# Table maximum of layer 2 moved from GpSimd to TensorE and VectorE

### What is the reference?

```python
# layer 1
h = x @ W
e = leaky_relu(s1[:, :, None] + s2[:, None, :], 0.2)   # s1 = h @ a1, s2 = h @ a2
x1 = layernorm(x + elu(softmax(where(adj > 0, e, -9e15)) @ h))
# layer 2, per head
xp = x1 @ W[h]
e = leaky_relu(e_src[:, None] + e_dst[None, :], 0.2)    # e_src = xp @ a_src, e_dst = xp @ a_dst
e = e + softplus(beta) * log(adj + 1e-6)
out = softmax(where(adj > 0, e, min)) @ xp
y = layernorm(x1 + concat(out over heads) @ W_out.T)
```

### What was edited?

The row maximum m8 is now written to 8 spare columns of e_pad (64 to 71), and the transpose of e_pad, which makes the row terms for layer 2, brings it along as rows 64 to 71. VectorE takes the maximum along these rows (`table_max` on VectorE), and a matmul spreads the result to all partitions (`spread_m8`). GpSimd has no reduction any more. The transposed row terms and M8 lie in XT, where they lay in HH and in SBUF; so the waits that guard the two banks change too. VectorE makes the row maximum inside the three-part split of the column sum, and makes the tables after `front_terms`; in the last step of layer 1 and in batch 0 of layer 2 the order of the engines' work is changed to fit.

```diff
@@ -91,6 +90,7 @@
         edes = sb("edes", [P, NT, NH])
         e_pad = sb("e_pad", [P, P])
         e_s = e_pad[:, 0:NT * H].rearrange("p (h t) -> p t h", h=H)
+        m8 = e_pad[:, NT * H:NT * H + H]
 
         csum3 = sb("csum3", [P, NH, VW, 3], BF16)
         csr = sb("csr", [1, D])
...
@@ -102,8 +102,7 @@
         edp = sb("edp", [P, NT, H])
         esm = sb("esm", [P, NT, H])
         Dexp = sb("Dexp", [P, NT, H])
-        m8 = sb("m8", [P, H])
-        M8 = sb("M8", [P, H])
+        m8T = sb("m8T", [P, 1])
         lp = sb("lp", [P, 1])
         tiny = sb("tiny", [P, 8])
         stats = sb("stats", [P, NT, 6])
...
@@ -175,6 +173,8 @@
         OUT = ctx.enter_context(nc.psum_tensor("OUT", [P, 3, 512], F32))
         cs0_ps = HH[0:1, 2, 260:388]
         cs1_ps = HH[0:1, 2, 300:428]
+        es_ps_t = XT[:, 512:512 + P]
+        M8 = XT[:, P:P + H]
 
         acc = [OUT[:, 0:2, :], HH[:, 0:2, :]]
         OPb = [HH[:, 2, :], OUT[:, 2, :]]
...
@@ -412,21 +413,9 @@
             pool.wait_ge(set_lnk, 5)
             pool.memset(csum3[0:1, :, VW - 1, 0], float(N)).then_inc(pad_ok, 1)
 
-            def table_max(b):
-
-                pool.wait_ge(ed_mx, b + 1)
-                if not is_first(b):
-                    pool.wait_ge(edp_ok, b)
-                pool.tensor_tensor(idle_m[:], lneps[:, 0:1], lneps[:, 0:1], ALU.add)
-                pool.partition_all_reduce(M8[:], m8[:], P, RMAX).then_inc(ed_gmx, 1)
-
             def step(b, q, _):
-                if is_last(b):
-                    table_max(b - 2)
                 if not is_first(b):
                     rsqrt_shift(b - 1)
-                if not before(b, 2) and not is_last(b):
-                    table_max(b - 2)
             l0_steps(pool, step)
 
 
...
@@ -460,12 +449,8 @@
                 for h in range(H):
                     values(b, h)
                     if is_first(b):
-                        if h == 1:
-                            table_max(BS - 2)
                         if h == T_FINISH:
                             rsqrt_shift(BS - 1)
-                        if h == H - 2:
-                            table_max(BS - 1)
                     elif h == H - 1:
                         rsqrt(b - 1)
             l1_batch(0)
...
@@ -546,7 +531,7 @@
                 act.wait_ge(es_ps, b + 1)
                 if not is_first(b):
                     act.wait_ge(es_st, b * 16)
-                a.activation(es_row[:], HH[0:NT * H, 0, 0:P], ACT.Copy).then_inc(es_ok, 1)
+                a.activation(es_row[:], es_ps_t[0:NT * H], ACT.Copy).then_inc(es_ok, 1)
 
             def normalise(b, q):
 
...
@@ -730,10 +715,13 @@
                 dve.wait_ge(pad_ok, 1)
                 v.tensor_scalar(emptyb[0:1, :], OUT[0:1, 0:2, :].rearrange("p k n -> p (k n)"), 0.0, EDGE, ALU.is_equal, ALU.mult).then_inc(empty_ok, 1)
 
-            def three_parts(links, src, rest, hi, mid, lo):
+            def three_parts(links, src, rest, hi, mid, lo, after_hi=None):
 
                 links.link(v.tensor_copy(hi, src))
-                links.link(v.tensor_tensor(rest, src, hi, ALU.subtract))
+                first_rest = v.tensor_tensor(rest, src, hi, ALU.subtract)
+                if after_hi:
+                    after_hi()
+                links.link(first_rest)
                 links.link(v.tensor_copy(mid, rest))
                 return v.tensor_tensor(lo, rest, mid, ALU.subtract)
 
...
@@ -842,28 +830,31 @@
                     for k, o in enumerate((edes[:, t0:t1, bass.ds(b * H, H)], e_s[:, t0:t1, :])):
                         v.tensor_copy(o if t0 else o.rearrange("p (k t) h -> p k t h", k=2),
                                       hv[..., D + k * H:D + (k + 1) * H])
+                edn = edes[:, :, bass.ds(b * H, H)].rearrange("p t e -> p e t")
                 if is_first(b):
                     dve.wait_ge(pad_ok, 2)
                 c3 = [csum3[0:1, bass.ds(b * H, H), KW:VW - 1, k] for k in range(3)]
                 three_parts(pl, cs1_ps.rearrange("o (h f) -> o h f", h=H),
-                            csr[:].rearrange("o (h f) -> o h f", h=H), *c3).then_inc(ed_ok, 1)
-                edn = edes[:, :, bass.ds(b * H, H)].rearrange("p t e -> p e t")
-                if not is_first(b):
-                    dve.wait_ge(ed_gmx, b)
-                v.tensor_copy(idle_v[:], lneps[:, 0:1])
-                v.tensor_reduce(m8[:], edn, AX.X, ALU.max).then_inc(ed_mx, 1)
+                            csr[:].rearrange("o (h f) -> o h f", h=H), *c3,
+                            lambda: v.tensor_reduce(m8, edn, AX.X, ALU.max)).then_inc(ed_ok, 1)
                 v.tensor_scalar(
 cmps[:, bass.ds(b * H, H), 0, :], edn, STEEP, None, ALU.mult)
                 v.tensor_scalar(cmps[:, bass.ds(b * H, H), 1, :], edn, -1.0, None, ALU.mult).then_inc(cmp_ok, 1)
                 pl.end()
 
+            def table_max(b):
+
+                dve.wait_ge(es_ps, b + 1)
+                v.tensor_reduce(m8T[NT * H:NT * H + H, :], es_ps_t[NT * H:NT * H + H], AX.X, ALU.max)\
+                 .then_inc(ed_mx, 1)
+
             def tables(b):
 
                 dve.wait_ge(ed_gmx, b + 1)
                 if not is_first(b):
                     dve.wait_ge(bexp_ok, b)
                 bh = bass.ds(b * H, H)
-                mb = M8[:].unsqueeze(1).to_broadcast([P, NT, H])
+                mb = M8.unsqueeze(1).to_broadcast([P, NT, H])
                 gl.begin(b)
                 v.tensor_tensor(edp[:], edes[:, :, bh], mb, ALU.subtract)
                 gl.link(v.tensor_tensor(esm[:], e_s, mb, ALU.add))
...
@@ -874,10 +865,12 @@
                 if is_last(b):
                     finish(b - 1, 1 - q, half + q - 1)
                     proj(b - 2)
+                    table_max(b - 2)
+                    compare(0, 0)
                     tables(b - 2)
-                    compare(0, 0)
                     compare(0, 1)
                     proj(b - 1)
+                    table_max(b - 1)
                     dve.wait_ge(out_ps, BS)
                     mask(0, 0)
                     divide(b, q)
...
@@ -894,9 +887,11 @@
                 if ahead:
                     front_max(b + 2)
                 if not before(b, 2):
-                    tables(b - 2)
+                    table_max(b - 2)
                 if ahead:
                     front_terms(b + 2)
+                if not before(b, 2):
+                    tables(b - 2)
                 divide(b, q)
 
             def compare(b, h):
...
@@ -1046,7 +1043,7 @@
                 if not is_first(b):
                     pe.wait_ge(h_ok, b)
                 if not before(b, 4):
-                    pe.wait_ge(es_ok, b - 3)
+                    pe.wait_ge(xp_ok, b - 3)
                 mm(cs0_ps, csx[q][:], W0[:, 0:D], start=True, stop=True)
                 for t in range(NT):
                     last = mm(tile(t, HH, D + 2), xT[:, t * P:(t + 1) * P], W0[:], start=True, stop=True)
...
@@ -1061,6 +1058,9 @@
             def spread_s1(b):
 
                 pe.wait_ge(s1_ok, b + 1)
+                if not before(b, 4):
+                    pe.wait_ge(es_ok, b - 3)
+                    pe.wait_ge(edp_ok, b - 3)
                 for t in range(NT):
                     last = nc.tensor.transpose(XT[:, t * P:(t + 1) * P],
                                                s1p[:, t:t + 1].to_broadcast([P, P]), ident[:])
...
@@ -1100,9 +1100,14 @@
 
             def transpose_es(b):
                 pe.wait_ge(ed_ok, b + 1)
-                pe.wait_ge(xp_ok, b + 1)
-                nc.tensor.transpose(HH[:, 0, 0:P], e_pad[:], ident[:])\
+                nc.tensor.transpose(es_ps_t, e_pad[:], ident[:])\
                   .then_inc(es_ps, 1)
+
+            def spread_m8(b):
+
+                pe.wait_ge(ed_mx, b + 1)
+                mm(M8, m8T[:].to_broadcast([P, P]), ident[:, NT * H:NT * H + H], start=True, stop=True)\
+                  .then_inc(ed_gmx, 1)
 
             def step(b, q, half):
 
...
@@ -1110,18 +1115,22 @@
                     products(b, q, 0, 1)
                     transpose_x1(b - 2, BS)
                     products(b, q, 1, 2)
-                    pe.wait_ge(es_ok, b - 2)
                     proj(b - 2, BS)
                     products(b, q, 2, 3)
                     transpose_es(b - 2)
-                    products(b, q, 3, PE_LAST)
+                    products(b, q, 3, 4)
+                    spread_m8(b - 2)
+                    products(b, q, 4, PE_LAST)
+                    pe.wait_ge(es_ok, b - 1)
+                    pe.wait_ge(edp_ok, b - 1)
                     transpose_x1(b - 1, BS)
-                    products(b, q, PE_LAST, NT - 1)
-                    pe.wait_ge(es_ok, b - 1)
+                    products(b, q, PE_LAST, PE_LAST + 1)
+                    pe.wait_ge(xp_ok, b - 1)
                     proj(b - 1, BS)
-
+                    products(b, q, PE_LAST + 1, NT - 1)
+                    transpose_es(b - 1)
                     products(b, q, NT - 1, NT)
```

(17 more changed lines are left out.)

### What did one profiled run look like?

How to read it: one execution, slowest core, us unless ns; L and a number is a source line. 1 busy time by engine, 2 the same in 40 slices (tenths; PEclk the granted TensorE clock), 3 DMA queues, 4 the chain that set the end, 5 groups by cost and what they waited for, 6 DMA issues and landing times.

```text
span 772.0 us, 25095 instructions
## 1 busy us (share of the span) xinstructions
PE 611.3 (79%) x10724; PEld 583.6 (76%) x10724; DVE 595.4 (77%) x991; ACT 565.3 (73%) x666; POOL 352.3 (46%) x279
## 2 busy tenths in 40 slices
PE   4558896887879627858599799699898897998983
PEld 3448896787868527857589699699798897997982
DVE  3765775855758423896499999999999999999963
ACT  2736955673756329757999999889899799799800
POOL 5000212402134021291567576667676676676800
PEclk9879999999999777879899999899899899899997
DMA  6600020230301411203322322423324214224020
GB/s 233 166 0 1 6 79 24 63 82 2 82 13 47 125 44 37 106 24 119 110 73 97 116 94 87 133 84 125 103 88 139 82 66 138 86 87 138 3 58 27
DMA packets 57065, 61.46 MB, mean 80 GB/s; under 512 B 5760, under 2 KB 47744, under 8 KB 56960
## 3 DMA queue, kind: packets, MB, share of 16 engines
q1 hardware_dynamic: 39200, 50.90, 20.2%
q10 hardware_dynamic: 17760, 8.95, 4.3%
HBM read 50.66 MB, written 8.65 MB: 77 GB/s over the span
## 4 chain that ended last, share of the span: by engine, by line
PE 30%; DVE 24%; issue 22%; POOL 11%; ACT 10%; DMA 1%; DVEq 1%; POOLq 0%; SPq 0%; ACTq 0%
DVE C L910 7%; PE HH L1200 7%; DVE Hm L920 7%; PE OUT L1200 5%; ACT Pt L527 5%; PE HH L1202 4%; PE OUT L1202 3%; DVE Sb L947 2%; POOL V L455 2%; DVE yout L980 2%; ACT x1b L558 2%; POOL V L456 2%; POOL rstd L407 2%; PE OUT L1080 2%; PE HH L1052 2%
## 5 line engine op out<-in xcount | busy, mean ns | idle before, releaser
L576 ACT ACTIVATE C<-srow,cmpq 128x1024 uint8<-128x1024 f32 x363 | 378.9, 1137 | 0.7 <-ACT es_row L549 0.7
L455 POOL TENSOR_TENSOR V<-V 128x272 f32<-128x272 f32 x64 | 151.4, 2365 | 5.0
L1200 PE MATMUL HH<-V,Hm 128*128 128x102 bf16 x2048 | 152.5, 220 | 0.0
L920 DVE SCALAR_TENSOR_TENSOR Hm<-C,Gt 128x2048 int32<-128x2048 int32 x64 | 146.4, 2288 | 0.0
L1080 PE MATMUL OUT<-hA,Pt 128*128 128x129 f32 x1024 | 132.7, 284 | 12.3 <-DVE hp L812 12.2
L1200 PE MATMUL OUT<-V,Hm 128*128 128x102 bf16 x2048 | 142.4, 212 | 0.0
L1080 PEld LDWEIGHTS OUT<-hA,Pt 128*128 128x128 f32 x1024 | 126.2, 200 | 13.9 <-issue 11.9
L910 DVE TENSOR_SCALAR C<-srow,cmpq 128x1024 uint8<-128x1024 f32 x149 | 133.0, 938 | 0.0
L1200 PEld LDWEIGHTS HH<-V,Hm 128*128 128x128 fp8e4 x2048 | 120.5, 103 | 0.0
L1200 PEld LDWEIGHTS OUT<-V,Hm 128*128 128x128 fp8e4 x2048 | 112.1, 98 | 0.1
L1202 PE MATMUL HH<-V,GtN 128*128 128x51 bf16 x2048 | 101.2, 191 | 5.6 <-issue 5.6
(11 more groups left out here) (150 smaller groups left out, 778.8 us busy)
## 6 DMA issues: line engine op xcount, KB each, us to landing
srow<-es_scratch SPq DMA_DIRECT2D x64, 512.0 KB, 3.9
xin<-in_x_dram SPq DMA_DIRECT2D x8, 512.0 KB, 6.1
Pt<-in_adj_dram SPq DMA_DIRECT2D x8, 512.0 KB, 5.6
xres<-in_x_dram SPq DMA_DIRECT2D x8, 512.0 KB, 5.4
xres<-x_scratch ACTq DMA_DIRECT2D x8, 512.0 KB, 7.1
out_dram<-yout ACTq DMA_DIRECT2D x8, 512.0 KB, 4.6
x_scratch<-x1b SPq DMA_DIRECT2D x7, 512.0 KB, 3.7
cmpq<-cmps SPq DMA_DIRECT2D x16, 32.0 KB, 3.8
```

Of the source, the lines that this page charges most:

```text
L455: vl.link(pool.tensor_tensor(w[:, :, 1], w[:, :, 0], hi[:, :, 0], ALU.subtract))
L576: last = a.activation(C[h % NC][:, c, :], srow[h % 4][:], ACT.Sigmoid, scale=STEEP, bias=cmpq[h // 4][:, h % 4, 0, c:c + 1])
L920: v.scalar_tensor_tensor(Hm[h % 2][:].rearrange("p t n -> p (t n)").bitcast(I32), C[h % NC][:].rearrange("p t n -> p (t n)").bitcast(I32), ...
L1200: mm(o, Hm[h % 2][:, c, t * P:(t + 1) * P], hi[:, c, :], start=False, stop=False)
```

### What were the times without the change?

| | |
|---|---|
| median of 3 runs | 777.02 us (773.74 to 777.74) |
| the profiled execution, its own time | 773.87 us |
| its span | 772.0 us |
| PE busy | 611.3 us, 79% |
| DVE busy | 595.4 us, 77% |
| ACT busy | 565.3 us, 73% |
| POOL busy | 352.3 us, 46% |
| mean granted TensorE clock | 0.911 of full speed |

### What was predicted before the run?

The prediction put GpSimd's reduction on the chain of layer 1's 32.2 us steps, and the hand-over and layer 2's first batch behind reductions. Its terms, 15, 18 and 12 us, made 45 us: 777 becomes 732 us, range 710 to 752 us.

### What happened to the run time?

Run time went down by 3.0%.

The kernel after takes 751.62 us against 775.38 us for the kernel before (medians of 4 runs each): the ratio is 0.9695, with a 95% interval of 0.9669 to 0.9721. That is 23.8 us less. The time lies just inside the range that was given, at its upper edge, and the gain is about half of the 45 us that were forecast. The profiled execution has a span of 748.8 us, 23.2 us less than before.

A forecast was written before the change was run, and what follows sets the result against it.

The forecast's parts named there:

- 15 us in the repeated steps of layer 1: Layer 1, five steps with a table: TensorE's 3.0 us wait ahead of front, for ScalarE's es_row copy, goes; 15 us.
- 18 us at the hand-over from layer 1 to layer 2: Between the layers: 18 of TensorE's 22.5 us of waiting, for the division and x1b behind reductions, go.
- 12 us in the first batch of layer 2: First batch of layer 2: two reductions hold GpSimd's values and VectorE's tables; 12 us for both, an estimate.
- GpSimd changes its code on both sides of a reduction: GpSimd's all-reduce: 0.40 us of execution follows 5.8 us of idle; the instruction behind waits 8.2 us more.
- GpSimd on the chain of each step: Layer 1's 32.2 us steps: GpSimd's reduction stands on the chain; VectorE waits for M, 13.9 us in four steps.
- The way to the other side: New XT waits hold every spread until VectorE's tables are done, moving the ring back 3 to 5 us per step; 783 us; chance of slower 0.04.

### Why was the prediction right in direction, with nearly twice the measured gain?

The prediction said that taking the maximum over partitions from GpSimd would make the kernel 45 us faster, in three terms: 15 us in the repeated steps of layer 1, 18 us at the hand-over from layer 1 to layer 2, and 12 us in the first batch of layer 2. Measured were 23.8 us (751.62 for 775.38 us, ratio 0.9695, interval 0.9669 to 0.9721). The time lies 0.4 us inside a range of 710 to 752 us; that is owed to the width of the range, as the first term was almost wholly wrong.

**The main cause of the gain.** GpSimd no longer holds up its other work at the hand-over and behind it. The rsqrt that the last layer norms of layer 1 need (it begins with nmean), and behind it the values of layer 2, queued behind the reductions. A reduction of 0.4 us had 5.8 to 8.6 us of idle time of GpSimd ahead of it there, and 6.8 to 8.2 us behind it where GpSimd had work ready. For batch 6, the statistics that VectorE hands over (mv) and the nmean of GpSimd, in the kernel before:

```profile
265.20 0.63 DVE L797 BATCH_NORM_AGGREGATE mv<-stats 128x2 f32<-128x6 f32 x8
...
276.76 0.40 POOL L421 PARTITION_ALL_REDUCE M<-m  x1 [6.12 <-issue]
284.30 0.20 POOL L405 TENSOR_TENSOR nmean<-zeros,mv 128x8 f32<-128x8 f32 x1 [7.15 <-issue]
```

and in the kernel after:

```profile
257.67 0.63 DVE L785 BATCH_NORM_AGGREGATE mv<-stats 128x2 f32<-128x6 f32 x8
...
258.38 0.20 POOL L406 TENSOR_TENSOR nmean<-zeros,mv 128x8 f32<-128x8 f32 x1 [10.28 <-DVE mv L785]
```

So nmean came 18.5 us behind the statistics, and comes 0.1 us behind them now. With four idle reductions put back at the places of the last four batches alone, read by nobody, it is 18.6 us again, TensorE's wait for the normalised output (x1b) goes from 3.4 back to 16.1 us, and the kernel takes 766.5 us: about three quarters of the gain are lost. With the reductions of the four repeated steps put back instead, tables waiting for them, it took 753.2 us against 751.6 us. In three of these four steps the idle time behind the reduction fell where GpSimd had to wait for VectorE's statistics anyway, 15.8 us; only in one did nmean come late, by about 7 us.

That GpSimd changes its code on both sides of a reduction, as the prediction put it, is not shown directly: the profile calls the idle time issue, and whether the time ahead of a reduction is already work of the reduction stays open. The Trainium skill, GPSIMD Engine Reference, section Instruction dispatch, says that the first call of a freshly loaded kernel pays a load of about 6 us with no visible instruction in the profile. The trace of the kernel before agrees with that in size for the time ahead of a reduction, 5.7 to 6.1 us in layer 1, but for 8.6 us at one place in layer 2; the second idle time, behind a reduction, of 6.8 to 8.2 us, is not in that sentence.

**The rest of the gain** fits waits for the maximum itself. VectorE's wait of 4.2 us for that of batch 6 in layer 2 is gone, and the idle reductions do not bring it back. At the hand-over VectorE had waited 6.5 and 6.6 us for two maxima, which are 0.5 us and nothing now, and TensorE's wait for the division of batch 6 fell from 8.3 to 1.8 us, beside a new one of 2.4 us; this was read from the traces. The two causes overlap at the hand-over, where ScalarE makes the tables ahead of x1b, and no run brings back the waits for the maximum without occupying GpSimd. Nor was the new order of the engines' work in the last step tried by itself.

**The term that failed: 15 us in the repeated steps.** The prediction took 3.0 us a step from TensorE's wait ahead of front, the projection of the input of the next batch but one, because the trace gave es_row, ScalarE's copy of the row terms out of the PSUM tile that front writes, as what ended the wait. It counted five steps, where the row of the trace has four waits, 12.0 us in all. The steps went from 32.2 to 31.9 us only. The wait had two holders that ended almost together. The trace of the kernel before shows it in the timeline of ACT and in the waits of TensorE's weight loads, which the prediction didn't use:

```profile
151.07 1.03 ACT L501 ACTIVATE xT<-XT 128x1024 f32<-128x1024 f32 x1
151.98 0.21 ACT L501 ACTIVATION_READ_ACCUMULATOR xT<-XT 128x1 f32 x1
152.07 0.27 ACT L549 ACTIVATE es_row<-HH 64x128 f32<-64x128 f32 x1
...
PEld HH L1050 <- ACT xT L501: 12.6, 4, 3.3
```

ScalarE copies xT, the transposed input that front multiplies, and right behind it es_row. The change took away es_row, and front began 1.17 us behind the start of the copy of xT instead of 1.41 us, as soon as xT was there: 0.24 us won in each of the four steps. With the copy of xT moved ahead as well, the kernel took 735.6 us and a step 27.5 us; with that move alone, in the kernel before, 765.8 us and 30.4 us. So the change is worth next to nothing a step as it was made, and 2.9 us a step once xT doesn't hold front. That this is near the forecast 3.0 us is in part luck: 1.7 us of it are the wait that was forecast, and most of the rest is one step in four in which GpSimd's rsqrt stood late behind a reduction.

The prediction also put GpSimd on the chain of each step, as VectorE waits for the maximum, 13.9 us in four steps, and as the instruction behind a reduction waits 8.2 us. The row of 8.2 us is of layer 2; in the repeated steps GpSimd's next instruction was late behind one reduction of four. VectorE's wait for the maximum did go, but in its place VectorE waits longer for front, 15.1 us in four steps for 12.2 us, and 7.4 us for the spread of front's maximum, where it did not wait before.

Behind the wait the clock added to the loss. In the kernel after, the granted clock of TensorE was 0.50 of full speed (1.2 GHz) in the 4.1 us behind a wait of 3.15 us, and with the copy of xT moved ahead it was 1.00 over four steps. The Trainium skill, TensorE: Matmul & The Clock Gate, section What's actually happening, says that the default state is throttled and activity releases it; these rows agree. The change did not lessen this loss: the 16 matmuls of front took 2.05, 2.69, 3.60 and 3.56 us in the four steps before, and 3.71, 3.84, 3.67 and 3.24 us after, 2.6 us more in all, which is more than the 0.24 us a step that front began earlier.

**The hand-over: 18 us forecast, 14.6 us measured.** The first mask of layer 2 (VectorE's instruction that applies the adjacency mask) starts 16.2 us earlier, 1.7 us of which were there when the repeated steps ended. This term was sound. Of TensorE's 22.5 us of waiting, 1.8 and 3.4 us remain, and a new wait of 2.4 us for the maximum came; the prediction had left 4.5 us.

**The first batch of layer 2: 12 us forecast, about 7 us kept.** By mask 9 of 64, the lead had grown from 16.2 to 26.1 us, 9.9 us more: 4.1 us from the tables of batch 6, 9.1 us around the second reduction, about 2 us from between, less 5 us for a new wait of TensorE, for the maximum of batch 7. By the end of layer 2, 3 us were lost again in small steps. With that new wait removed by spreading one head later, the kernel took 749.4 us, not told apart from 751.6 us by their intervals, and the 5 us won had shrunk to about 1 us by the last mask. So the later heads take up part of what the start gains.

**The way to the other side**, in which the new waits on the shared PSUM tile hold the spreads until the tables are done, did not come: no wait of TensorE ahead of the row-term spread stands among its waits in the repeated steps after the change. Nor do the tables come later on the whole: ScalarE begins them 8.6 to 10.2 us behind the start of the copy of xT in the four steps, where it was 8.6 to 11.3 us with GpSimd.

### What carries over to other kernels?

Where a wait ends, look at everything that ends within a few tenths of a microsecond of its releaser, on the same engine above all: removing the named holder alone wins only the distance to the next one. A short reduction on GpSimd can cost tens of times its own duration in the idle times on both sides of it (0.4 us between idle times that add up to 13 to 17 us here), and what counts is which of GpSimd's other results somebody waits for at that place: the four reductions inside the loop were nearly free while another copy held TensorE anyway, and the four at the hand-over and behind it were not.

### What was not expected of the hardware?

In the kernel after, one TensorE wait of 3.15 us was followed by a granted clock of 0.50 for 4.1 us and 0.65 for the next 3.1 us, so that front took 3.84 us instead of 2.05 us and the tile behind it 2.85 us instead of 1.95 us: 2.7 us on top of the wait. Removing most of the wait so won 4.5 us a step in the trace, more than the wait itself.

Shorter waits did it too, but not each time. A wait of 2.34 us in the kernel after was followed by a clock of 0.58 for 4.0 us, and front took 3.71 us. In the kernel before, a wait of 2.66 us was followed by a clock of 1.00, and front took 2.05 us. With the copy of xT moved ahead in the kernel before, the same wait of 2.10 us in four steps was followed by a front of 3.42 us in one and of 2.05 us in the other three.
